# Attention with its scores made once: a ring of score tiles in SBUF, a running maximum, and denominators added by GpSimd

## The edit

The scores are made once, with keys on the partitions. ScalarE copies each tile from PSUM into a ring of 38 tiles in SBUF. VectorE keeps a running elementwise maximum over the 25 key tiles of a chunk; TensorE turns it, VectorE reduces it to one number per query, and TensorE spreads that number over 128 partitions in PSUM. VectorE subtracts it in place from the tile 29 tiles behind, ScalarE takes the exponential in place 30 behind, and TensorE weighs and GpSimd adds the denominators 32 behind. All 175 tiles of a batch form one unrolled sequence of 223 steps; theta and phi of the next batch are made in its last steps. The padded output is stored chunk by chunk instead of batch by batch; its edges are zeroed by two DMAs. The later stages are as before. The diff, cut to its core:

```diff
-NB = 5
 TWICE = NM * MT - L
+TILES = NC * NM
+MQ = CH // 4
+SUB_LAG, EX_LAG, AV_LAG = 29, 30, 32
+RING = 38
+STEPS = TILES + AV_LAG + 16
...
-            mx = sb("mx", [MT, NC, NM], scope=s)
-            mxr = sb("mxr", [MT, NM], scope=s)
-            nh = sb("nh", [NM, 3, MT], BF16, scope=s)
-            nr = sb("nr", [NM, 2, MT], scope=s)
-            nrow = sb("nrow", [3, L], BF16, scope=s)
-            pex = sb("pex", [MT, NB, CH], scope=s)
-            acc = sb("acc", [MT, CH], scope=s)
+            ring = sb("ring", [MT, RING, CH], scope=s)
+            tmax = sb("tmax", [MT, 2, CH], scope=s)
+            mcol = sb("mcol", [MQ, 4], scope=s)
+            acc = sb("acc", [MT, 2, CH], scope=s)
...
-            xnp = sb("xnp", [P, NT, HP, WP], scope=s)
+            xnp = sb("xnp", [P, NT, 8, WP], scope=s)
             pp = s.enter_context(nc.psum_tensor("pp", [P, 8, 512], F32))
-            T, M0, M1 = (pp[:, NB + i, 0:CH] for i in range(3))
+            T = [pp[:, 3 + i, 0:CH] for i in (0, 1)]
+            MB, M0, M1 = (pp[:, i, 0:CH] for i in (5, 6, 7))
...
+            def slot(i):
+                return ring[:, i % RING, :]
+
+            def added(c, m):
+
+                return c * (NM - 1) + max(m, 1) - 1
+
+            def chained(i):
+
+                c, step = divmod(i - (NM - 1 + AV_LAG), NM)
+                return (c, step) if 0 <= c < NC else (None, None)
...
-                def scores_t(b, c, m):
-                    pe.wait_ge(ex, done(NM, b * NC + c, m - NB))
-                    pe.matmul(pp[0:MT, m % NB, 0:CH], ph[:, tile_at(m)], th[:, bass.ds(c * CH, CH)],
-                              start=True, stop=False)
-                    pe.matmul(pp[0:MT, m % NB, 0:CH], ones3[:], nrow[:, bass.ds(c * CH, CH)],
-                              start=False, stop=True).then_inc(st_mm, 1)
...
+                def scores(b, i):
+                    c, m = divmod(i, NM)
+                    pe.wait_ge(cp_s, done(TILES, b, i - 3))
+                    pe.matmul(pp[:, i % 3, 0:CH], ph[:, tile_at(m)], th[:, c * CH:(c + 1) * CH],
+                              start=True, stop=True).then_inc(qk_mm, 1)
+
+                def maxima_turned(b, c):
+                    g = b * NC + c
+                    pe.wait_ge(mx_s, done((NM - 1) * NC, b, added(c, NM - 1)))
+                    pe.wait_ge(ln_s, done_two(g - 2))
+                    for j in range(4):
+                        mm = pe.matmul(pp[0:MQ, 7, j * MT:(j + 1) * MT], tmax[:, c % 2, j * MQ:(j + 1) * MQ], ident[:],
+                                       start=True, stop=True)
+                    mm.then_inc(mt_mm, 1)
+
+                def maxima_spread(b, c):
+                    g = b * NC + c
+                    pe.wait_ge(mc_s, done(1, g))
+                    pe.wait_ge(sub_s, done(TILES, b, c * NM - 1))
+                    for j in range(4):
+                        mm = pe.matmul(pp[:, 5, j * MQ:(j + 1) * MQ], mcol[:, j:j + 1].to_broadcast([MQ, P]),
+                                       ident[0:MQ, 0:MQ], start=True, stop=True)
+                    mm.then_inc(mb_mm, 1)
...
+                def weigh(b, i):
+                    c, m = divmod(i, NM)
+                    pe.wait_ge(ex, done(TILES, b, i))
                     if m == 0:
-                        pe.wait_ge(tr_s, done(1, g - 1))
-                    pe.matmul(T, gT[:, m, :], pex[:, m % NB, :], start=(m == 0), stop=(m == NM - 1))\
-                      .then_inc(av, 1)
-
-                def chain(g, step):
-                    if step == 0:
-                        pe.wait_ge(acc_s, done(NM, g, NM - 1))
-                        pe.matmul(M0, ones[0:MT, :], acc[:], start=True, stop=True).then_inc(den_mm, 1)
-                    if step == 4:
+                        pe.wait_ge(tr_s, done_two(b * NC + c - 2))
+                    pe.matmul(T[c % 2], gT[:, m, :], slot(i), start=(m == 0), stop=(m == NM - 1)).then_inc(av, 1)
+
+                def chain(b, c, step):
+                    g = b * NC + c
+                    if step == 1:
+                        pe.wait_ge(acc_s, done((NM - 1) * NC, b, added(c, NM - 1)))
+                        pe.wait_ge(xc_s, done(1, g - 1))
+                        pe.matmul(M0, ones[:], acc[:, c % 2, :], start=True, stop=True).then_inc(den_mm, 1)
...
+                    values(b)
...
+                    for i in range(STEPS):
+                        c, m = divmod(i, NM)
+                        if m == 2 and 0 < c <= NC:
+                            maxima_turned(b, c - 1)
+                        if i < TILES:
+                            scores(b, i)
+                        if 0 <= i - AV_LAG < TILES:
+                            weigh(b, i - AV_LAG)
+                        if m == 3 and 0 < c <= NC:
+                            maxima_spread(b, c - 1)
+                        if i == TILES:
+                            pe.wait_ge(a_load, 16 * b + 32)
+                            pe.wait_ge(cp_s, done(TILES, b, TILES - 1))
+                        if 0 <= i - TILES < 2 * NC:
+                            g = (b + 1) * NC + (i - TILES) // 2
+                            (phi if (i - TILES) % 2 else theta)(g, (i - TILES) // 2)
+                        c, step = chained(i)
+                        if c is not None:
...
+                def keep(b, i):
+                    act.wait_ge(qk_mm, done(TILES, b, i))
+                    if i >= RING:
+                        act.wait_ge(av, done(TILES, b, i - RING))
+                        act.wait_ge(acc_s, done((NM - 1) * NC, b, added(*divmod(i - RING, NM))))
+                    act.copy(slot(i), pp[:, i % 3, 0:CH]).then_inc(cp_s, 1)
+
+                def exponential(b, i):
+                    act.wait_ge(sub_s, done(TILES, b, i))
+                    act.activation(slot(i), slot(i), ACT.Exp, scale=scale).then_inc(ex, 1)
...
+                    for i in range(STEPS):
+                        if 0 <= i - EX_LAG < TILES:
+                            exponential(b, i - EX_LAG)
+                        if i < TILES:
+                            keep(b, i)
+                        if 0 <= i - TILES < 2 * NC and (i - TILES) % 2 == 0:
+                            theta((b + 1) * NC + (i - TILES) // 2, (i - TILES) // 2)
+                        c, step = chained(i)
+                        if c is not None:
+                            chain(b, c, step)
...
+                def add(b, i):
+                    c, m = divmod(i, NM)
+                    pool.wait_ge(ex, done(TILES, b, i))
+                    at, n = own(m), (NM - 1) * NC
+                    if m == 1:
+                        pool.wait_ge(acc_s, done(n, b, added(c, 1) - 1))
+                        pool.wait_ge(den_mm, done_two(b * NC + c - 2))
+                        pool.tensor_tensor(acc[:, c % 2, :], slot(i - 1), slot(i), ALU.add).then_inc(acc_s, 1)
+                    elif m > 1:
+                        pool.wait_ge(acc_s, done(n, b, added(c, m - 1)))
+                        pool.tensor_tensor(acc[at, c % 2, :], acc[at, c % 2, :], ring[at, i % RING, :], ALU.add)\
+                            .then_inc(acc_s, 1)
...
+                def largest(b, i):
+                    c, m = divmod(i, NM)
+                    n = (NM - 1) * NC
+                    if m == 0:
+                        return
+                    dve.wait_ge(cp_s, done(TILES, b, i))
+                    if m == 1:
+                        dve.wait_ge(mt_mm, done_two(b * NC + c - 2))
+                        dve.tensor_tensor(tmax[:, c % 2, :], slot(i - 1), slot(i), ALU.max).then_inc(mx_s, 1)
+                    else:
+                        dve.wait_ge(mx_s, done(n, b, added(c, m - 1)))
+                        dve.tensor_tensor(tmax[:, c % 2, :], tmax[:, c % 2, :], slot(i), ALU.max).then_inc(mx_s, 1)
+
+                def maxima(g):
+                    dve.wait_ge(mt_mm, done_two(g))
+                    dve.wait_ge(mb_mm, done(1, g - 1))
+                    dve.tensor_reduce(mcol[:], pp[0:MQ, 7, :].rearrange("p (j m) -> p j m", j=4), AX, ALU.max)\
+                       .then_inc(mc_s, 1)
+
+                def subtract(b, i):
+                    dve.wait_ge(mb_mm, done(1, b * NC + i // NM))
+                    dve.tensor_tensor(slot(i), slot(i), MB, ALU.subtract).then_inc(sub_s, 1)
...
+                    for i in range(STEPS):
+                        c, m = divmod(i, NM)
+                        if i < TILES:
+                            largest(b, i)
+                        if m == 2 and 0 < c <= NC:
+                            maxima(b * NC + c - 1)
+                        if 0 <= i - SUB_LAG < TILES:
+                            subtract(b, i - SUB_LAG)
+                        if 0 <= i - TILES < 2 * NC and (i - TILES) % 2:
+                            phi((b + 1) * NC + (i - TILES) // 2, (i - TILES) // 2)
+                        c, step = chained(i)
+                        if c is not None:
+                            chain(b, c, step)
```

(210 more changed lines are left out.)

21 lines of the change are left out of this document (10 added, 11 removed).

## The program it belongs to

```python
theta, phi, g = conv1x1(x, ...), conv1x1(x, ...), conv1x1(x, ...)      # (8, 128, 3136)
scores = einsum('bdn,bdm->bnm', theta, phi) * DI ** (-0.5)
p = softmax(scores, axis=-1)
t = einsum('bdm,bnm->bdn', g, p)
out = conv1x1(t, out_w, out_b)
out = (out - bn_mean) * (bn_gamma * rsqrt(bn_var + eps)) + bn_beta
x = out + x
x = _pvm(x, ...)      # layer norm, four selective-scan branches, layer norm, projection
```

## Baseline

| | us |
|---|---|
| time, median of 3 (lowest, highest) | 25664.48 (25663.56, 25668.66) |
| the profiled execution, its time | 25662.41 |
| its span in the trace | 25660.6 |
| busy over the span: TensorE | 21806.5 (85%) |
| VectorE | 21746.1 (85%) |
| ScalarE | 15488.8 (60%) |
| GpSimd | 19837.6 (77%) |

### Its profile

How to read it: one execution, slowest core, us unless ns; L and a number is a source line. 1 busy time by engine, 2 the same in 40 slices (tenths; PEclk the granted TensorE clock), 3 DMA queues, 4 the chain that set the end, 5 groups by cost and what they waited for, 6 DMA issues and landing times. The chain is left out here.

```text
span 25660.6 us, 306440 instructions
## 1 busy us (share of the span) xinstructions
PE 21806.5 (85%) x67164; PEld 7633.5 (30%) x67164; DVE 21746.1 (85%) x14552; ACT 15488.8 (60%) x30387; POOL 19837.6 (77%) x10550
## 2 busy tenths in 40 slices
PE   9999999888888888888888888888888888888888
PEld 3444444322222222222222222222222222222223
DVE  4444444599999999999999999999999999999994
ACT  2222222466666666666666666666666666666665
POOL 0000000399999999999999999999999999999995
PEclk9999999988888888888888888888888888888888
DMA  0000000367776776776776776777677777677765
GB/s 23 20 15 15 16 15 16 70 150 150 151 151 150 151 151 149 152 151 150 151 151 149 151 151 150 150 151 151 150 151 151 150 151 151 149 150 151 151 150 136
DMA packets 2037244, 3202.95 MB, mean 125 GB/s; under 512 B 315720, under 2 KB 2026504, under 8 KB 2026640
## 3 DMA queue, kind: packets, MB, share of 16 engines
q1 hardware_dynamic: 2035344, 3182.87, 57.1%
HBM read 1402.39 MB, written 131.24 MB: 60 GB/s over the span
## 5 line engine op out<-in xcount | busy, mean ns | idle before, releaser
L1233 DVE TENSOR_TENSOR_SCAN hb<-ex,hb 128x898 f32<-128x898 f32 x7168 | 14278.4, 2016 | 356.2 <-ACT ex L998 355.8
L1164 POOL TENSOR_TENSOR prod<-hb,wb 128x896 f32<-128x896 f32 x7168 | 13696.8, 1929 | 781.5 <-DVE hb L1233 616.5
L998 ACT ACTIVATE ex<-wb,A 128x448 f32<-128x448 f32 x14340 | 8545.0, 629 | 4099.5 <-DVE hb L1233 4064.0
L1177 POOL TENSOR_TENSOR hb<-wb 128x896 f32<-128x896 f32 x2688 | 5613.5, 2088 | 0.0
L827 PE MATMUL y_ps<-prod,sum_n 128*32 128x448 f32 x28704 | 3792.3, 607 | 1610.8 <-POOL prod L1164 1610.2
L1243 DVE TENSOR_TENSOR hb<-wb,d_ps 128x1792 f32<-128x1792 f32 (+1 forms) x2689 | 4539.1, 1688 | 208.6 <-PE d_ps L818 208.6
L818 PE MATMUL d_ps<-bcs,sel_b 32*128 32x448 f32 x5378 | 3230.2, 685 | 657.9 <-DVE hb L1243 656.2
L564 POOL TENSOR_TENSOR xh<-xc,rs 128x448 f32<-128x448 f32 x112 | 142.6, 1294 | 4664.7 <-ACT rs L516 4664.7
L532 ACT ACTIVATE pex<-pp 128x448 f32<-128x448 f32 x1400 | 760.4, 543 | 3263.1 <-PE pp L401 3222.5
L603 DVE TENSOR_TENSOR acc<-acc,pex 128x448 f32<-128x448 f32 x1344 | 856.0, 637 | 1745.8 <-ACT pex L532 1735.8
L827 PEld LDWEIGHTS y_ps<-prod,sum_n 128*32 128x32 f32 x28704 | 599.8, 112 | 4100.2 <-POOL prod L1164 3221.3
(11 more groups left out here) (163 smaller groups left out, 23337.6 us busy)
## 6 DMA issues: line engine op xcount, KB each, us to landing
wb<-st SPq DMA_DIRECT2D x14368, 112.0 KB, 2.3
wb<-scratch_bc SPq DMA_DIRECT2D x3588, 336.0 KB, 5.7
scratch_bc<-bcs SPq DMA_DIRECT2D x898, 56.0 KB, 6.6
xc_pad<-scratch_xn SPq DMA_DIRECT2D x34, 841.0 KB, 10.1
xc_pad<-scratch_xn SPq DMA_DIRECT2D x34, 840.8 KB, 13.4
xg<-in_x SPq DMA_DIRECT2D x9, 3136.0 KB, 10.2
scratch_xn<-xnp SPq DMA_DIRECT2D x8, 3364.0 KB, 9.6
xs<-scratch_xn SPq DMA_DIRECT2D x231, 116.0 KB, 2.6
```

The lines of the kernel that those rows point to most:

```text
L998: ins = act.activation(ex[:, s % 2, 512 * i + 63 * (1 - i):512 * i + 63 * (1 - i) + CH], wb[:, T.par(off), DL + g, :], ACT.Exp, scale=A[:, ...
L1164: pool.tensor_tensor(prod[:, s % 4, :, :], state(k)[:, g:g + 2, :], wb[:, T.par(), CN + k:CN + k + 1, :].to_broadcast([P, 2, CH]), ALU.mult)\
L1177: pool.tensor_tensor(state(k)[:, g:g + 2, :], wb[:, T.par(), DU + g:DU + g + 2, :], wb[:, T.par(), b:b + 1, :].to_broadcast([P, 2, CH]), A ...
L1233: dve.tensor_tensor_scan(o, a, o, 0.0, ALU.mult, ALU.add).then_inc(h_s, 1)
```

## Forecast, written ahead of the run

A serial ScalarE-VectorE loop of 2.4 us a step was to bound attention: 26 + 348 + 35 + 50 + 35 = 494 us a batch against 596, saving about 820 us over 8 batches: 24,850 us, range 24,500 to 25,150.

## Measured

The edit saved 1.1% of the run time.

The changed kernel takes 25390.97 us (median of 4, 25386.73 to 25400.78) against 25666.57 us before (median of 4, 25663.56 to 25669.48): a ratio of 0.9893, 95% interval 0.9876 to 0.991, so 1.1% faster. The forecast was 24,850 us, 24,500 to 25,150: the direction was right, the size not.

A forecast was written before the change was run, and what follows sets the result against it.

The forecast's parts named there:

- closed circle: Attention, ScalarE and VectorE queues: copy, maximum, subtraction and exponential never overlap, 2.4 us a step, 348 us for 145 full steps.
- Before the change a batch takes about 596 us: Attention before the change: one batch takes about 596 us, bounded by TensorE at 1.99 us a tile step.
- TensorE would need 1.70 us a step: Attention after the change, without one score pass and the shift: TensorE needs 1.70 us a tile step, about 400 a batch.
- GpSimd's addition at 1.29 us fits beside it: Attention's full steps: GpSimd's denominator addition, 1.29 us, fits beside the 2.4 us step of ScalarE and VectorE.
- chain and bubbles: Attention, 7 chunks a batch: per-chunk chain and bubble at each maximum's spread, estimated at 5 us each, 35 us.
- The rival: GpSimd's additions stretch VectorE's maximum and subtraction to 1.29 us: step 3.7, batch 680, total 26,350 us; slower: chance 0.04.
- Filling steps: Start of each attention batch: 29 filling steps at 0.9 us take 26 us.
- Draining, last chain and values: End of each attention batch: draining steps with 14 projections 50 us, last chain and values 35 us.

## Afterwards

### Why the prediction was right about the circle and wrong about its length

The main cause of the outcome: the change takes one float32 score pass and the bf16 shift off TensorE, but hands the pace to a closed circle through ScalarE and VectorE of 2.91 us a tile, where TensorE alone would need 1.50. Moving the exponential, with the weighing and the addition behind it, one tile further back, and nothing else, gave 24,241 us in place of 25,391 us. Of that circle 0.60 us is VectorE's maximum held up by GpSimd's addition; cutting the additions to 8 columns gave 24,831 us. The forecast was 24,850 us, 24,500 to 25,150.

- **Before the change a batch takes about 596 us, and TensorE bounds it.** Right: 597.4 us, and TensorE was busy 93% of the first 3800 us.
- **TensorE would need 1.70 us a step after the change.** Too long: its float32 matmuls stood 0.75 us apart without the bf16 shift, 1.50 us a step. The forecast time didn't rest on it, as the circle was longer.
- **The closed circle: copy, maximum, subtraction, exponential without overlap, 2.4 us a step.** The mechanism was right. It is seen in ScalarE's 1938.1 us of waiting for VectorE's subtraction and VectorE's 1357.0 us of waiting before its maximum, 1326.0 of them for ScalarE's copy, and shown by the one tile of distance. Where GpSimd was quiet the step was 2.31 us.
- **"GpSimd's addition at 1.29 us fits beside it."** This is the step that failed. It fits in GpSimd's own time (1.175 us in a step of 2.91), but it isn't free for VectorE: the maximum went from 0.63 to 1.23 us where they met, 1.03 in the mean. (1.033 - 0.63) x 161 maxima is 65 us a batch, about 520 us in all, and the miss is 25,391 - 24,850 = 541 us. By parts of a batch, the full steps with chain and bubbles took 434 us for a forecast of 383, and the rest behind them 102 for 85. With the additions cut to 8 columns the kernel took 24,831 us; with whole additions and the maximum reading PSUM, 24,891 us. That the first of these is within 20 us of the forecast is in part luck: its steps of 2.31 us were 13 us a batch cheaper than 145 of 2.4, and the rest of a batch behind them took 9 us more than forecast.
- **The rival: GpSimd's additions stretch maximum and subtraction to 1.29 us each, 26,350 us.** It named the right mechanism and priced it wrong. Only the maximum, with both operands in SBUF, was held, and to 1.03 us in the mean. The subtraction, with one operand in PSUM, took 0.609 us; in the circle it mostly runs after the addition has ended, but with the exponential one tile further back an addition overlaps most subtractions, and they took 0.61 us there too. The forecast gave a slower kernel a chance of 4% and its range, with a top at 25,150, had no room for half of this effect.
- **Filling steps 26, chain and bubbles 35 us a batch.** The filling took 25. With the additions cut to 8 columns the 145 full steps of a batch took 369.7 us, which leaves 369.7 - 145 x 2.31 = 35 us for chain and bubbles: right. In the changed kernel itself they took 433.6 us, only 12 more than 145 x 2.91, because a quarter of its steps are shorter, most often 2.3 us, the length of a step with no addition beside the maximum. The largest bubble is the spread of a chunk's maximum, which TensorE may start only after the subtraction of the same step:

```profile
720.03 0.51 ACT L548 COPY ring<-pp 128x448 f32<-128x448 f32 x1
...
721.81 0.61 DVE L659 TENSOR_TENSOR ring<-ring,pp 128x448 f32<-128x448 f32 x1
...
722.57 2.02 PE L463 MATMUL pp<-ident,mcol 112*128 112x112 f32 x8 [6.01 <-DVE ring L659]
...
724.38 1.70 PE L446 MATMUL pp<-th,ph 128*128 128x448 f32 x2
...
726.19 0.53 ACT L548 COPY ring<-pp 128x448 f32<-128x448 f32 x1 [3.16 <-PE pp L446]
```

From one copy to the next it is 6.16 us in place of 2.91. TensorE stood idle for 6.01 us before the spread and then ran it and the next score at half rate (1.70 us for a score).
- **Draining, last chain and values, 85 us a batch.** It took 102, and 94 with the additions cut to 8 columns. Of the 8 us between the two, 6 are TensorE's wait for the last addition of a batch (48.7 us in 8 waits). What the other 9 us above the forecast are was not tried.

TensorE's granted clock fell too, to 0.90 over the first 3800 us from 0.97, and it would be a tempting cause. It doesn't set the step: from 690 to 702 us it is 1.00, and from 816 to 834 us, in and after a wait of TensorE of 4.56 us, it is 0.67 to 0.81, and in both stretches the copies start 2.91 us apart (in the second from 820.21 to 831.85 us). It does lengthen the bubbles, as the half-rate spread above shows; how much that is in sum was not tried.

```profile
690.00:702.00 12.00, 7.16 (x17) 2.79 (x17) 6.68 (x8) 4.34 (x10) 4.52 (x4) 1.00 0.00 1
716.00:722.00 6.00, 0.56 (x2) 0.00 (x0) 3.70 (x6) 1.99 (x4) 2.72 (x3) 0.76 0.00 0
722.00:726.00 4.00, 3.43 (x11) 2.64 (x12) 0.42 (x1) 0.58 (x1) 1.13 (x1) 0.51 0.00 0
...
816.00:822.00 6.00, 1.44 (x3) 0.56 (x3) 4.82 (x6) 1.70 (x4) 2.12 (x2) 0.67 0.00 0
822.00:828.00 6.00, 6.00 (x13) 2.87 (x12) 3.70 (x6) 3.23 (x6) 2.26 (x2) 0.76 0.00 0
828.00:834.00 6.00, 2.99 (x6) 1.22 (x5) 4.70 (x6) 1.99 (x4) 2.35 (x2) 0.81 0.00 0
```

(Columns: stretch and its length, then busy us with instruction counts of PE, PE's loads, DVE, ACT and POOL, the granted clock, DMA.)

The hold-up agrees with the Trainium skill, "SBUF — State Buffer", section "SBUF: two separate sides": a VectorE operation with two SBUF inputs and a GpSimd operation that reads SBUF exclude each other for the whole instruction, and the later one waits. In this trace an addition of 1.13 us that began 0.38 us earlier made the maximum 1.23 us long, to be set beside 0.75 us left of the addition and 0.63 us of a maximum alone, together 1.38: the hold-up was 0.60 us of the 0.75 that were left, so nearly all of the addition, but not quite all. With one operand in PSUM the maximum took 0.62.

### What to carry to other kernels

When two in-order queues hand work to each other, write down which step's item each waits for: if a step of one waits for the step just done by the other, and that one for the step of the first, the engines take turns whatever their load, and one more tile of distance can be worth more than the whole change (1,150 us, where the change itself gained 276). Before giving GpSimd work that runs beside VectorE, look for VectorE operations on the critical path with both operands in SBUF: in a closed circle the two start in the same phase at most steps, so the hold-up is paid again and again (882 of 1288 maxima here). Reading one operand from PSUM, where it still lies, takes it away.

### What the runs showed of the hardware

- A VectorE maximum of 128 x 448 float32 took 0.63 us alone and 1.23 us when it began 0.38 us behind a GpSimd addition of 1.13 us, if both of its operands were in SBUF, and 0.62 us with one in PSUM. GpSimd's addition kept 1.13 us in that order of starts; with the circle open, where the order varies, its mean rose from 1.175 to 1.259 us.
- The small bf16 matmul that added the negated maximum in the kernel before cost TensorE more than its own 0.29 us: a tile step with it and two float32 matmuls was 1.99 us at a granted clock of 1.00, and two float32 matmuls without it are 1.50 us (0.75 each), so it was worth 0.49 us. Beside it each of the two float32 matmuls took 0.85 us from its start to the next.
- The granted clock stayed at 1.00, the 2.4 GHz level, where TensorE waited 1.14 us in each step (690 to 702 us). It was 0.76 from 716 to 722 us, where TensorE waited nearly throughout, and 0.51, near the 1.2 GHz level, in the 4 us behind.
